# Attention and cross-attention of a decoder layer in one program block

### What does this kernel compute?

```python
x = _layernorm(x + attn(x))              # 32 x 64 x 512, 32 heads, causal
x = _layernorm(x + xattn(x, ctx, ctx))   # linear attention, see below
x = _layernorm(x + ffn(x))               # silu(gate) * up, down; 1792 wide

def xattn(q, k, v):                      # per batch: 64 channels x 512 positions
    qh, kh, vh = Wq @ q, Wk @ k, Wv @ v  # 8 heads of 64
    qh = softmax(qh, axis=-2) * SCALE    # over the channels of a head
    kh = softmax(kh, axis=-1)            # over the positions
    context = einsum('bhdn,bhen->bhde', kh, vh)
    out = Wo @ einsum('bhde,bhdn->bhen', context, qh) + bo
    return out / max(norm(out, axis=1), 1e-12) * g * sqrt(64)
```

### Which lines change?

Both phases now stand in one block and share one PSUM tensor. The attention phase returns one function for each engine, which the cross phase calls with hooks. The rounding and splitting of the cross weights and of the first context moves from the last attention pass to the place behind the first one. The layer-norm terms are computed in two parts: pairs 0 to 11 in the pass before the last, pairs 12 to 15 in the first cross iteration. Pair 0 is normalised in the pass before the last, loaded at once and split in the last pass. The product of the value and output weights moves from step 3 to step 1 of the last pass. The four key steps of pair 0 stand among the last pass's products, their maxima and exponentials likewise, and the last pass's two projections go to PSUM banks of their own.

```diff
 # SyncE
+            sp.wait_ge(kq_done, 4 * NT)
+            load_first_pair()              # ctxT, x_raw of pair 0, g
+            sp.wait_ge(y_done, 2 * NT)
+            load_xres(NT - 1)
 # GpSimd
+                if last:
+                    pool.wait_ge(shift_done, 8 * NT)
+                    low_first_pair()
                 residual(t)
+            attention(0, False)
...
+            for w in range(2):
+                pool.wait_ge(cross.w_rounded, 2 * w + 2)
+                low_part(pool, cross.w_same[w], cross.w_raw[w], 1).then_inc(cross.w_split, 1)
...
+            low_part(pool, cross.c_split, cross.c_raw, 1).then_inc(cross.c_ready, 1)
+            with pool.Fori(1, NT - 1) as t:
+                attention(t, False)
 # ScalarE
                 if not last:
                     act.wait_ge(kdiag_ready, 16 * HC * (t + 1))
+                else:
+                    split_first_pair()
                 for u in range(4):
                     for s in range(2):
                         evacuate(t, 2 * u + s)
+                    if last and u == 1:
+                        copy_wvo()
...
-                        elif u < 3:
-                            round_cross_operand(u)
+                if last:
+                    exp_k(0, 0)
                 oT(t, 0)
+            attention(0, True, False)
+            for n in range(3):
+                round_cross_operand(n)
...
+            early_root()
+            attention(NT - 1, False, True)
+            exp_k(0, 1)
+            oT(NT - 1, 1)
 # VectorE
+                if early:
+                    early_variances()
+                if last:
+                    max_k(0, 0)
                 normalise(t, 1)
                 oT(t, 0)
                 if not last:
                     v(t + 1, 0)
+                    if early:
+                        early_terms()      # terms of pairs 0 to 11, normalise(0)
+                    y(t, 0)
...
+            attention(NT - 1, False, True)
+            max_k(0, 1)
+            max_k(0, 2)
             oT(NT - 1, 1)
+            y(NT - 1, 0)
             y_stats(NT - 1, 0)
+            first_scores()                 # max_k(0, 3), copy_k(0, 0), max_q(0, 0)
             y(NT - 1, 1)
             y_stats(NT - 1, 1)
 # VectorE and ScalarE, first cross iteration
+                    max_q(0, 1)
+                    layer_norm_variances(2, late)
...
+                    sum_q(0, 2)
+                    layer_norm_terms(2, late)
...
                     copy_k(i, 3)
+                    if first:
+                        layer_norm_root(2, late)
                     exp_q(i, 2)
 # TensorE
+                    elif u == 1:
+                        pe.wait_ge(v_ready, 8 * t + 8)
+                        pe.wait_ge(y_done, 2 * t + 2)
+                        mix_cross_weights()
+                    elif u == 2:
+                        pe.wait_ge(cross.wvo_ready, 2)
+                        project_k(0, 0)
                     elif u == 3:
-                        mix_cross_weights()
+                        pe.wait_ge(masked_done, 8 * t + 10)
+                        project_k(0, 1)
...
                 oT(t, 0)
                 if not last:
                     pe.wait_ge(kq_ready, 4 * t + 7)
                     v(t + 1, 0)
+                else:
+                    project_k(0, 2)
                 oT(t, 1)
...
-                    else:
-                        pe.wait_ge(y_done, 2 * t + 2)
                 project(t, 0)
...
             attention(NT - 1, False, True)
-                pe.wait_ge(y_done, 2 * NT + 1)
+            project_k(0, 3)
             project(NT - 1, 1)
```

More of the change, by code:

```diff
@@ L53, with __init__ @@
 class NormOperands:
-    def __init__(self, nc, c, cross):
+    def __init__(self, nc, c, cross, ones_r):
         def sem(name):
@@ new lines, in attention_sync, with load_xT, load_xres, wait_xT @@
+        def attention_sync(sp, load_first_pair):
+            def load_xT(t):
+                sp.dma_start(xT[:, :, :], xT_d[:, :, bass.ds(t * TOK, TOK)]).then_inc(xT_in, 16)
+            def load_xres(t):
+                sp.dma_start(xb[:, :, :], x_d[:, bass.ds(t * 2, 2), :]).then_inc(xres_in, 16)
+            def wait_xT(t):
+                for low_ready in xTlow_ready:
+                    sp.wait_ge(low_ready, t + 1)
+            def diagonal(t):
+                sp.wait_ge(kq_ready, 4 * t + 2)
+                for h in range(HC):
+                    sp.dma_start(k_diag[HD * h:HD * h + HD, :, h % (HC // 2), :],
+                                 kT[HD * h:HD * h + HD, :, :]).then_inc(kdiag_ready, 16)
+            sp.dma_start(xT[:, 0:DC // 2, :], xT_d[:, 0:DC // 2, 0:TOK]).then_inc(xT0_in, 16)
+            for i, (w, first, end) in enumerate(pieces):
+                sp.dma_start(staged(i), wT_d[w][:, first:end, :]).then_inc(w_in[i], 16)
+                if i == 1:
+                    sp.dma_start(xT[:, DC // 2:, :], xT_d[:, DC // 2:, 0:TOK]).then_inc(xT_in, 16)
+                if i == 3:
+                    sp.dma_start(bq_col[:, :], b_d[0]).then_inc(bias_in, 16)
+                    sp.dma_start(bk_col[:, :], b_d[1]).then_inc(bias_in, 16)
+                if i == 5:
+                    sp.dma_start(bv_all[:, :], bv_d).then_inc(bv_in, 16)
+            load_xres(0)
+            sp.dma_start(bo_all[:, :], bo_d).then_inc(bo_in, 16)
+            sp.wait_ge(zeros_ready, 1)
+            diagonal(0)
+            wait_xT(0)
+            load_xT(1)
+            for half in range(2):
+                rows = slice(L * half, L * half + L)
+                for w in range(2):
+                    sp.dma_start(cross.w_raw[w][rows, :], xwT_d[w]).then_inc(cross.w_in, 16)
+                sp.dma_start(cross.c_raw[rows, :, :], ctx_d[:, 0:2, :]).then_inc(cross.c_in, 16)
+                sp.dma_start(cross.bo[rows, :], xbo_d).then_inc(cross.small_in, 16)
+            with sp.Fori(0, NT - 2) as t:
+                diagonal(t + 1)
+                wait_xT(t + 1)
+                load_xT(t + 2)
+                sp.wait_ge(y_done, 2 * t + 4)
+                load_xres(t + 1)
+            diagonal(NT - 1)
+            sp.wait_ge(kdiag_ready, 16 * HC * NT)
+            sp.dma_start(wv, xwv_d).then_inc(cross.small_in, 16)
+            sp.dma_start(woT, xwoT_d).then_inc(cross.small_in, 16)
+            sp.wait_ge(kq_done, 4 * NT)
+            load_first_pair()
+            sp.wait_ge(y_done, 2 * NT)
+            load_xres(NT - 1)
+            sp.wait_ge(xres_in, 16 * NT)
@@ new lines, in y_stats, with attention @@
+            def y_stats(t, p):
+                dve.wait_ge(y_done, 2 * t + p + 3)
+                dve.tensor_copy(landed[:, 0:1], landed[:, 1:2])
+                dve.bn_stats(stats[:, bass.ds((2 * t + p) * 6, 6)], y1[:, bass.ds(2 * t + p, 1), :])\
+                   .then_inc(cross.stats_landed, 1)
+            v(0, 0)
+            def attention(t, first, last, early=False):
+                for s in range(2):
+                    masked(t, s)
+                if not first:
+                    oT(t - 1, 1)
+                for s in range(2):
+                    row_max(t, s)
+                if not first:
+                    y_stats(t - 1, 0)
+                v(t, 1)
+                if not last:
+                    low_x(t + 1)
+                for u in range(1, 4):
+                    for s in range(2):
+                        masked(t, 2 * u + s)
+                    for s in range(2):
+                        row_max(t, 2 * u + s)
+                    if u == 1 and not first:
+                        y(t - 1, 1)
+                        y_stats(t - 1, 1)
+                    if u == 2:
+                        normalise(t, 0)
+                if early:
+                    early_variances()
+                if last:
+                    max_k(0, 0)
+                normalise(t, 1)
+                oT(t, 0)
+                if not last:
+                    v(t + 1, 0)
+                    if early:
+                        early_terms()
+                    y(t, 0)
@@ new lines, in attention_vector, with attention_tensor, three, kq @@
+            attention(0, True, False)
+            with dve.Fori(1, NT - 2) as t:
+                attention(t, False, False)
+            attention(NT - 2, False, False, early=True)
+            attention(NT - 1, False, True)
+            max_k(0, 1)
+            max_k(0, 2)
+            oT(NT - 1, 1)
+            y(NT - 1, 0)
+            y_stats(NT - 1, 0)
+            first_scores()
+            y(NT - 1, 1)
+            y_stats(NT - 1, 1)
+        def attention_tensor(pe, project_k):
+            def three(out, stat_hi, stat_lo, mov_hi, mov_lo, c, n=DC):
+                parts = [(stat_hi, mov_hi), (stat_hi, mov_lo), (stat_lo, mov_hi)]
+                for k, (a, b) in enumerate(parts):
+                    ins = pe.matmul(out, a, b, start=(c == 0 and k == 0), stop=(c == n - 1 and k == 2))
+                return ins
+            def kq(t, n, half, arriving=False):
```

(192 more changed lines are left out.)

821 lines of the change are left out of this document (328 added, 493 removed).

### What did one profiled run look like?

The page is one execution under the profiler, slowest core; times in us unless marked ns, Lnnn a source line. Parts: engine busy times, 40 slices in busy tenths (PEclk is TensorE's granted clock), DMA queues, the critical chain, the costliest instruction groups (busy, mean ns, idle before and its releaser), DMA issues. The chain is left out here.

```text
span 1054.9 us, 23542 instructions
## 1 busy us (share of the span) xinstructions
PE 1006.7 (95%) x8276; PEld 749.4 (71%) x8276; DVE 742.5 (70%) x1407; ACT 567.1 (54%) x1175; POOL 451.4 (43%) x428
## 2 busy tenths in 40 slices
PE   6999999999978699999999999998999999999996
PEld 6888988888856466666666666665677777777774
DVE  4565466457558589999999999989565775685643
ACT  5433443343356477777777777775344344344333
POOL 3422342243254344555555545545345445454222
PEclk9999999999998899999999999999899999999999
DMA  8312211120113722122222222210000000000001
GB/s 246 73 42 41 60 29 50 40 60 20 22 40 88 232 51 50 50 55 59 65 50 50 50 50 50 50 30 0 2 1 16 5 20 20 0 20 20 1 21 40
DMA packets 47682, 49.24 MB, mean 47 GB/s; under 512 B 21792, under 2 KB 31776, under 8 KB 47648
## 3 DMA queue, kind: packets, MB, share of 16 engines
q1 hardware_dynamic: 47648, 48.78, 17.6%
HBM read 31.99 MB, written 4.19 MB: 34 GB/s over the span
## 5 line engine op out<-in xcount | busy, mean ns | idle before, releaser
L803 POOL TENSOR_TENSOR e<-e,q_inv 128x512 f32<-128x512 f32 x128 | 130.8, 1043 | 131.7 <-DVE q_inv L994 131.5
L1392 POOL TENSOR_TENSOR h_lo<-h,h_hi 128x256 f16<-128x256 f32 x112 | 77.3, 692 | 183.2 <-ACT h_hi L1438 182.2
L1181 PEld LDWEIGHTS ps_b<-ident,e 128*128 128x128 f32 x1024 | 116.8, 143 | 47.1 <-issue 21.6
L254 POOL TENSOR_TENSOR prob<-prob,neg_max 128x512 f32<-128x512 f32 x64 | 65.4, 1043 | 194.2 <-DVE neg_max L429 194.2
L1181 PE MATMUL ps_b<-ident,e 128*128 128x128 f32 x1024 | 137.1, 278 | 11.1 <-ACT ekT L877 10.3
L1434 ACT ACTIVATE gate<-ps_c 128x256 f32<-128x256 f32 x112 | 42.9, 383 | 173.7 <-PE ps_c L1614 173.6
L1539 DVE TENSOR_TENSOR h<-ps_c,gate 128x256 f32<-128x256 f32 x112 | 45.3, 405 | 102.8 <-ACT gate L1434 102.8
L1614 PE MATMUL ps_c<-x2T_hi,wg 128*128 128x256 f16 x448 | 105.2, 275 | 3.7 <-DVEq L1474 3.6
L1614 PE MATMUL ps_c<-x2T_lo,wg 128*128 128x256 f16 x448 | 105.1, 275 | 0.0
L1614 PE MATMUL ps_c<-x2T_lo,wu 128*128 128x256 f16 x448 | 104.6, 274 | 0.0
L1614 PE MATMUL ps_c<-x2T_hi,wu 128*128 128x256 f16 x448 | 104.6, 274 | 0.0
(11 more groups left out here) (198 smaller groups left out, 2477.5 us busy)
## 6 DMA issues: line engine op xcount, KB each, us to landing
c_raw<-in_ctx SPq DMA_DIRECT2D x32, 256.0 KB, 3.8
x_raw<-y SPq DMA_DIRECT2D x64, 128.0 KB, 2.3
xb<-in_x SPq DMA_DIRECT2D x8, 512.0 KB, 3.5
k_diag<-kT SPq DMA_DIRECT2D x64, 64.0 KB, 2.4
ctxT<-in_ctxT SPq DMA_DIRECT2D x32, 128.0 KB, 2.3
out<-result SPq DMA_DIRECT2D x8, 512.0 KB, 2.8
xT<-in_xT SPq DMA_DIRECT2D x7, 512.0 KB, 3.4
wg<-in_wgT SPq DMA_DIRECT2D x1, 1792.0 KB, 8.2
```

What stands on the lines that cost most here:

```text
L254: pool.tensor_tensor(scores, scores, neg_max[:, s, :].unsqueeze(2).broadcast_to([P, HC, L]), ALU.add).then_inc(shift_done, 1)
L803: pool.tensor_tensor(es, es, q_inv[:, n, b, :].unsqueeze(2).broadcast_to([P, XH, HW]), ALU.mult)\
L1181: ins = pe.transpose(t_bank(b)[:, P * r:P * r + P], e[:, slot, b, P * r:P * r + P], ident[:, :])
L1392: pool.tensor_tensor(h_lo[:, f, :], h[:, f % 2, :], h_hi[:, f, :], ALU.subtract).then_inc(h_ready, 1)
```

### How fast was the old version?

| quantity | value |
|---|---|
| time, median of 3 runs | 1056.19 us (1056.12 to 1058.42) |
| time of the profiled execution | 1056.72 us |
| span of the profiled execution | 1054.9 us |
| TensorE busy (PE) | 1006.7 us, 95% of the span |
| VectorE busy (DVE) | 742.5 us, 70% |
| ScalarE busy (ACT) | 567.1 us, 54% |
| GpSimd busy (POOL) | 451.4 us, 43% |

### What did the forecast say?

TensorE was taken to set the pace, except for 46.3 us of waits from the last attention pass to the first query product. Gains and costs of 13 - 2 - 0.5 + 1 = 11.5 us gave 1044.7 us, between 1041 and 1048.5.

### Faster or slower?

The edit saved 1.2% of the run time.

The changed kernel takes 1045.38 us (median of 4 runs, 1043.46 to 1045.53) against 1056.88 us of the kernel before in the same runs (median of 4): ratio 0.988, 95% interval 0.9865 to 0.9895. The profiled execution took 1045.48 us, its span is 1043.6 us, 11.3 us less than before.

What follows compares the result with a forecast made beforehand.

Steps and rivals of the forecast that it cites:

- 13 us off the start of the query products: Between last attention pass and cross phase: query products start near 312 instead of 325.15 us, 13 us earlier.
- two of the four key steps to be free: In the last attention pass: two key steps fill waits, the rest with ScalarE's exponentials cost about 1 us.
- 2 us off for VectorE's and ScalarE's additional work in the first cross iteration: First cross iteration: second-pair residual additions, statistics, late variances and two table loads of 1.28 us give back 2 us.
- 0.5 us off for operands prepared between the first passes: Between the first attention passes: preparing operands on GpSimd gives back 0.5 us.
- 1 us for the throttled clock that goes: Around 300 to 320 us: TensorE's mean granted clock of 0.87 no longer throttled, gaining 1 us.
- the sum of 11.5 us: Whole kernel: the forecast's terms, 13 - 2 - 0.5 + 1, make it 11.5 us faster.
- Its rival: Last pass: ScalarE and VectorE work stalls scores to transposes; operand preparation stalls the second; about 1060 us, slower 0.03.

### Why was the prediction right?

The main cause of the 11.5 us (1056.88 to 1045.38, ratio 0.988) is that the first pair of cross-attention no longer has its preparation and its key products behind the last attention product. From the last pass's first score product to the first query product, the interval by which the parts are measured below, the trace shows 32.62 us instead of 46.32. The granted clock is not the cause: its mean was 0.986 in the profiled execution before and 0.987 after, and in later runs the three executions of the kernel before at 0.987 or 0.988 took 1054.99 to 1056.94 us.

Which part of it does what, was measured by putting parts back. With only the merged block kept, the ratio to the kernel before is 0.999 (0.9975 to 1.0005): the block boundary itself was worth about 1 us, or nothing. With the layer-norm terms of the first 12 pairs computed a pass earlier as well, so that the pair can be normalised behind the first of the last pass's two residuals, the ratio is 0.9909 and the interval 38.79 us: most of the gain, since the first pair's normalisation and its exponentials no longer stand behind the last residual's statistics, the root and two table loads. (The interval was 47.25 us with only the merged block kept; some 3 us of that step belong to a lower clock in that trace.) With the pair also normalised and loaded in the passes before, but the key products behind the last attention product, the interval is 36.78 us. With the key products early but the pair late it is 38.62, no better than with both late. Only both together give 32.62. The last three intervals are read from one trace each; the times of these kernels (ratios 0.9925 with the key products late, 0.9926 with the pair late, 0.9909 with both) differ by less than their uncertainty, so the order among them rests on the traces alone. Early key products are worth nothing by themselves, because they sit beside the longer chain of normalising, transfer and splits (8.4 us); once that chain is gone, the products are all that stands between the last product and the query products.

Point by point:

- The forecast took 13 us off the start of the query products; it was 13.70. It held two of the four key steps to be free and allowed 1 us for the rest. All four together cost 0.64 us: with them the last pass takes 31.99 us, with them alone put behind it 31.35. That the kernel before took 32.04 without them is no measure, since it rounded the cross operands in that pass.
- It took 2 us off for VectorE's and ScalarE's additional work in the first cross iteration. This term was wrong. The work costs time in the second iteration, 2.06 us to the mixing product and 1.39 us more behind it, where TensorE's clock was lower, but TensorE then waits for a context transfer queued behind the feed-forward weights, and that wait shrank from 9.51 to 6.01 us. From the first pair's keys-times-context product to the end of the wait it is 29.65 us before and 29.60 after. In the first iteration it costs nothing either: with or without the late terms TensorE takes 5.08 us to the end of its one wait, and has none behind it. With the late terms left out, TensorE reaches the mixing product 2.05 us sooner, the wait is 9.51 us again and the ratio is 0.9888: nothing gained. The step that failed: reading a cost off two engines' rows without asking whether a wait further down the same path would take it back.
- It took 0.5 us off for operands prepared between the first passes. No run shows it: in the run without the late terms, whose program is otherwise the same up to there and whose clock was full in the start, the last pass began at 278.90 us against 278.83 before. But four other runs that prepare the operands as early, at the same clock, began it between 278.41 and 279.44, so half a microsecond can't be told from nothing.
- It added 1 us for the throttled clock that goes. The granted clock between 300 and 320 us did rise from 0.87 to 1.00, and behind the first query product that gave back 1.47 us, more than forecast. But TensorE then waits 2.09 instead of 0.84 us for ScalarE's copies, so that the first iteration is only 0.22 us shorter. The gain of the clock was eaten by the next wait, which the forecast had not looked for.
- So the mechanism was right, but that the sum of 11.5 us met the median exactly is luck: at least 2 us were taken off that weren't lost, 0.8 us of the clock's gain did not arrive, and in the start the profiled execution lost 2.37 us to the clock. Without that its span would have been about 13.7 us shorter than before (11.30 + 2.37), an estimate. How many of the four timed executions lost it is open; three, the profiled one among them, took 1045.27 to 1045.53 us, the fastest 1043.46.
- Its rival, that work on ScalarE and VectorE stalls the chain of scores and transposes in the last pass, came only as the 0.64 us above: the first transposes stand 7.85 us after the pass's start in both traces (278.83 to 286.68, 281.20 to 289.05), and the pass as a whole is no longer than before.

### What carries over to other kernels?

A wait in a trace is what is left of a chain, not its length: the first pair's wait showed 2.95 us, and putting its preparation back alone cost 6.00 from the last pass's start to the first query product. Where two chains run side by side to the same product, shortening one shows little until the other is gone, so test each alone and both. Before a cost is taken off or a gain added, look down the same path for a wait that hangs on an earlier event: up to its length it pays for what is lost between that event and its end, and swallows what is gained there.

### What did the runs show of the hardware?

The same sequence of TensorE instructions with the same waits was granted different clocks in two kernels that differ on the other engines. Windows of the last pass's second half, first of the run with only the merged block kept, then of the run with the layer-norm terms early and both other parts put back:

```profile
297.44:311.44 14.00, 11.49 (x66) 8.57 (x63) 3.07 (x6) 4.93 (x7) 3.56 (x4) 0.63 0.00 0
```

```profile
297.16:311.16 14.00, 10.60 (x80) 7.97 (x77) 4.43 (x10) 3.54 (x6) 3.56 (x4) 1.00 0.04 9
```

The wait ahead was 0.74 us in the one and 0.73 us in the other; the mean clock was 0.63 (mostly the level of 1.2 GHz) in the one and full, 2.4 GHz, in the other, and the last product came 3.15 us later after the pass's start (34.51 against 31.36). Whether that is chance is open: both traces with only the merged block kept show the low clock there, and none of the other six does. But it varies between executions of one kernel too: the ten of the first of these had mean clocks from 0.978 to 0.987 and took 1060.43 to 1053.62 us. The same happened in the start of the program, where the program was the same (0.79 in the kernel after against 1.00 without the late terms between 24 and 32 us). Where TensorE works with waits between, a few us between two executions can be the clock alone, and an interval of the trace has to be read together with the granted clock in it. The Trainium skill, "TensorE: Matmul & The Clock Gate", says in its section "The HAM clock gate (the "warmup" mystery)" that the point at which the clock rises varies from run to run. The rows here go further: a fall that comes in one execution is missing in another.

A change of ScalarE's table costs 1.28 us and nothing behind it: in the kernel after the load at 324.77 ends at 326.05 us and the exponential starts at 326.06. The Trainium skill, "ScalarE: Activation LUTs", section "What ACT_TABLE_LOAD costs", gives about 1283 ns for the load, which the rows confirm, and a drain of about 1380 ns beside it, which they don't show.
